# Another order of the prologue of a gated recurrent layer with ternary weights, on all engines and in its transfers

### Which function is being tuned?

```python
# x, v = ctx_2048: (8, 256, 512) f32; w_gate, w_up: (2048, 512); w_down: (512, 2048)
k = layernorm(x)
# wkv: a recurrence along the 256 tokens for each channel, w = -exp(time_decay), u = time_first
#   y_t = (A_t + exp(u + k_t) v_t) / (B_t + exp(u + k_t))
#   A_{t+1} = exp(w) A_t + exp(k_t) v_t ;  B_{t+1} = exp(w) B_t + exp(k_t)
x = x + tanh(g_xattn) * wkv(time_decay, time_first, k, v)
# bit_linear: weights and tokens quantised
#   wq = clip(round(w / mean|w|), -1, 1) * mean|w|       (mean over the whole matrix)
#   xq = round(x * 127 / max|x|) / 127 * max|x|          (max of each token)
h = layernorm(x)
a = bit_linear(h, w_up) * relu(bit_linear(h, w_gate)) ** 2
a = a * rsqrt(mean(a**2) + 1e-6) * subln_weight
out = x + tanh(g_ffn) * bit_linear(a, w_down)
```

### What was edited?

The same steps stand in another order in the prologue of all five lists, and the loads of the inputs and weights are issued in another order. The loop and the last part are as before. Some weight steps change the engine: `weight_abs` of (0, 0) and `weight_round` of (1, 1), (1, 2) and (1, 3) go to VectorE; `weight_round(0, 1)` and `weight_abs` of (1, 0), (2, 3) to ScalarE, `weight_round(2, 3)` too; `weight_round(2, 2)` to VectorE and `weight_round(1, 0)` to GpSimd; `weight_ternary` of (0, 1) and (2, 1) from ScalarE to GpSimd and of (1, 1) from GpSimd to ScalarE. `ln2_center(Batch(0), 0)` goes to GpSimd, `ln2_center(Batch(1), 0)` to ScalarE.

```diff
--- before.py
+++ after.py
@@ -311,26 +311,26 @@
                 sp.sem_inc(out_free[s], 16)
 
             load_x(Batch(0))
+            load_x(Batch(1))
+            load_w(0, 3)
             load_v(Batch(0))
-            load_x(Batch(1))
+            load_w(0, 1)
             load_w(0, 2)
-            load_w(0, 1)
             load_w(0, 0)
-            load_w(0, 3)
+            load_w(1, 2)
+            load_v(Batch(1))
+            load_x(Batch(2))
+            load_w(1, 0)
             load_w(1, 3)
-            load_v(Batch(1))
-            load_w(1, 2)
-            load_x(Batch(2))
             load_w(1, 1)
-            load_w(1, 0)
             load_w(2, 1)
             load_w(2, 0)
+            load_x_again(Batch(3))
+            load_w(2, 2)
             load_w(2, 3)
-            load_w(2, 2)
+            load_v_again(Batch(2))
+            load_v_again(Batch(3))
             load_subln()
-            load_x_again(Batch(3))
-            load_v_again(Batch(3))
-            load_v_again(Batch(2))
 
             for n in range(1, B - 2):
                 prev, fourth = Batch(n - 1), Batch(n + 3)
@@ -480,27 +480,27 @@
 
             turn_exp(Batch(0), 0)
             turn_exp(Batch(0), 1)
+            turn_exp(Batch(1), 0)
             weight_total(0)
-            turn_exp(Batch(1), 0)
             turn_y(Batch(0), 0)
             turn_y(Batch(0), 1)
+            turn_exp(Batch(1), 1)
             weight_total(1)
-            turn_exp(Batch(1), 1)
             turn_xq(Batch(0), 0)
+            turn_exp(Batch(2), 0)
+            turn_y(Batch(1), 0)
             gate_up(Batch(0), 0, 0)
+            turn_xq(Batch(0), 1)
             gate_up(Batch(0), 0, 1)
             weight_total(2)
-            turn_y(Batch(1), 0)
-            turn_xq(Batch(0), 1)
             gate_up(Batch(0), 0, 2)
             turn_y(Batch(1), 1)
             gate_up(Batch(0), 0, 3)
             gate_up(Batch(0), 1, 0)
-            turn_exp(Batch(2), 0)
             gate_up(Batch(0), 1, 1)
+            turn_xq(Batch(1), 0)
             gate_up(Batch(0), 1, 2)
             turn_exp(Batch(2), 1)
-            turn_xq(Batch(1), 0)
             gate_up(Batch(0), 1, 3)
             turn_q(Batch(0), 0, 0)
             gate_up(Batch(1), 0, 0)
@@ -683,59 +683,59 @@
             sc.wait_ge(param_exp, 5)
 
             exp_k(Batch(0))
-            weight_abs(0, 2)
+            weight_abs(0, 3)
             weight_abs(0, 1)
             invert_denom(Batch(0), 0)
-            weight_abs(0, 0)
-            weight_abs(0, 3)
             exp_k(Batch(1))
+            weight_abs(0, 2)
             invert_denom(Batch(0), 1)
+            weight_abs(1, 2)
+            weight_round(0, 1)
             weight_round(0, 2)
-            weight_abs(1, 2)
+            ln2_square(Batch(0), 0)
             weight_ternary(0, 2)
-            ln2_center(Batch(0), 0)
+            weight_abs(1, 0)
+            ln2_center(Batch(0), 1)
             weight_abs(1, 1)
-            ln2_square(Batch(0), 0)
-            weight_ternary(0, 1)
+            weight_abs(2, 1)
             invert_denom(Batch(1), 0)
-            ln2_center(Batch(0), 1)
-            weight_round(1, 0)
+            invert_denom(Batch(1), 1)
+            exp_k(Batch(2))
+            ln2_square(Batch(0), 1)
             ln2_quant(Batch(0), 0)
-            exp_k(Batch(2))
+            weight_ternary(1, 1)
             evict_xq(Batch(0), 0)
-            ln2_square(Batch(0), 1)
-            weight_round(1, 1)
-            invert_denom(Batch(1), 1)
+            weight_abs(2, 3)
             relu(Batch(0), 0, 0)
+            ln2_quant(Batch(0), 1)
+            ln2_center(Batch(1), 0)
+            square(Batch(0), 0, 0)
+            ln2_square(Batch(1), 0)
             relu(Batch(0), 0, 1)
-            weight_abs(2, 1)
+            evict_xq(Batch(0), 1)
             square(Batch(0), 0, 1)
-            square(Batch(0), 0, 0)
-            ln2_quant(Batch(0), 1)
+            relu(Batch(0), 0, 2)
             weight_round(2, 1)
-            evict_xq(Batch(0), 1)
-            relu(Batch(0), 0, 2)
-            ln2_square(Batch(1), 0)
             square(Batch(0), 0, 2)
-            weight_ternary(2, 3)
+            weight_round(2, 3)
             relu(Batch(0), 0, 3)
             ln2_center(Batch(1), 1)
             square(Batch(0), 0, 3)
+            relu(Batch(0), 1, 0)
+            weight_ternary(2, 0)
+            square(Batch(0), 1, 0)
+            sum_squares(Batch(0), 0)
+            ln2_quant(Batch(1), 0)
             ln2_square(Batch(1), 1)
-            relu(Batch(0), 1, 0)
-            sum_squares(Batch(0), 0)
-            square(Batch(0), 1, 0)
-            weight_ternary(2, 0)
             relu(Batch(0), 1, 1)
-            relu(Batch(0), 1, 2)
-            ln2_quant(Batch(1), 0)
+            evict_xq(Batch(1), 0)
             square(Batch(0), 1, 1)
             invert_denom(Batch(2), 0)
+            relu(Batch(0), 1, 2)
+            relu(Batch(0), 1, 3)
             square(Batch(0), 1, 2)
-            evict_xq(Batch(1), 0)
-            relu(Batch(0), 1, 3)
-            weight_ternary(2, 1)
             square(Batch(0), 1, 3)
+            weight_ternary(2, 3)
 
             for n in range(1, B - 2):
                 prev, b, nxt, third = Batch(n - 1), Batch(n), Batch(n + 1), Batch(n + 2)
@@ -1079,64 +1079,65 @@
             times_v(Batch(0), 1)
             scan(Batch(0), 1)
             numer_denom(Batch(0), 1)
+            weight_abs(0, 0)
             weight_scale(0)
+            ln1_stats(Batch(2))
+            times_v(Batch(1), 0)
+            residual(Batch(0), 0)
+            scan(Batch(1), 0)
+            residual(Batch(0), 1)
+            numer_denom(Batch(1), 0)
             weight_abs(1, 3)
-            times_v(Batch(1), 0)
-            scan(Batch(1), 0)
-            ln1_stats(Batch(2))
-            residual(Batch(0), 0)
-            weight_round(0, 1)
-            ln2_max(Batch(0), 0)
-            numer_denom(Batch(1), 0)
-            weight_abs(1, 0)
-            residual(Batch(0), 1)
+            times_v(Batch(1), 1)
+            scan(Batch(1), 1)
+            numer_denom(Batch(1), 1)
             weight_scale(1)
             gate_up_scale()
+            ln2_max(Batch(0), 0)
             ln2_scale_max(Batch(0), 0)
-            times_v(Batch(1), 1)
+            ln2_max(Batch(0), 1)
+            weight_round(1, 1)
             ln2_scale_recip(Batch(0), 0)
             ln2_scale_set(Batch(0), 0)
-            scan(Batch(1), 1)
-            numer_denom(Batch(1), 1)
-            ln2_max(Batch(0), 1)
             weight_abs(2, 0)
+            weight_abs(2, 2)
             ln2_scale_max(Batch(0), 1)
-            weight_abs(2, 2)
             ln2_scale_recip(Batch(0), 1)
-            weight_abs(2, 3)
+            residual(Batch(1), 0)
             ln2_scale_set(Batch(0), 1)
+            weight_round(1, 3)
+            weight_round(1, 2)
+            act_chunk(Batch(0), 0, 0)
+            ln2_max(Batch(1), 0)
             weight_scale(2)
-            act_chunk(Batch(0), 0, 0)
-            residual(Batch(1), 0)
+            weight_round(2, 0)
             act_chunk(Batch(0), 0, 1)
-            weight_round(2, 3)
+            residual(Batch(1), 1)
+            out_scale()
+            weight_round(2, 2)
+            act_chunk(Batch(0), 0, 2)
             ln1_stats(Batch(3))
-            act_chunk(Batch(0), 0, 2)
-            residual(Batch(1), 1)
-            weight_round(2, 0)
-            ln2_max(Batch(1), 0)
+            ln2_scale_max(Batch(1), 0)
+            ln2_scale_recip(Batch(1), 0)
+            times_v(Batch(2), 0)
             act_chunk(Batch(0), 0, 3)
-            out_scale()
-            ln2_scale_max(Batch(1), 0)
-            times_v(Batch(2), 0)
             scan(Batch(2), 0)
-            ln2_scale_recip(Batch(1), 0)
+            ln2_scale_set(Batch(1), 0)
+            abs_max(Batch(0), 0)
             act_chunk(Batch(0), 1, 0)
-            ln2_scale_set(Batch(1), 0)
+            q_max(Batch(0), 0)
             numer_denom(Batch(2), 0)
-            abs_max(Batch(0), 0)
+            q_recip(Batch(0), 0)
             act_chunk(Batch(0), 1, 1)
-            q_max(Batch(0), 0)
+            q_set(Batch(0), 0)
             ln2_max(Batch(1), 1)
-            q_recip(Batch(0), 0)
-            q_set(Batch(0), 0)
             times_v(Batch(2), 1)
+            ln2_scale_max(Batch(1), 1)
             act_chunk(Batch(0), 1, 2)
-            ln2_scale_max(Batch(1), 1)
+            act_chunk(Batch(0), 1, 3)
+            weight_ternary(2, 2)
             scan(Batch(2), 1)
             ln2_scale_recip(Batch(1), 1)
-            act_chunk(Batch(0), 1, 3)
-            weight_ternary(2, 2)
             numer_denom(Batch(2), 1)
             ln2_scale_set(Batch(1), 1)
             act_chunk(Batch(1), 0, 0)
@@ -1368,41 +1369,40 @@
             pool.memset(neg_round[:, :], -ROUND).then_inc(consts_set, 1)
             pool.wait_ge(halves_set, 1)
 
+            rstd1(Batch(0))
             narrow_ident()
-            rstd1(Batch(0))
```

(33 more changed lines are left out.)

### What does the profiler show before the change?

The page is one execution under the profiler, slowest core; times in us unless marked ns, Lnnn a source line. Parts: engine busy times, 40 slices in busy tenths (PEclk is TensorE's granted clock), DMA queues, the critical chain, the costliest instruction groups (busy, mean ns, idle before and its releaser), DMA issues.

```text
span 260.4 us, 4104 instructions
## 1 busy us (share of the span) xinstructions
PE 210.1 (81%) x1238; PEld 112.2 (43%) x1238; DVE 226.6 (87%) x376; ACT 234.3 (90%) x378; POOL 209.3 (80%) x281
## 2 busy tenths in 40 slices
PE   0112326596599989998999899989998999999985
PEld 0111212242245544554455445544654445444544
DVE  5888989999999999999999999999988866595681
ACT  5589999999999999999999999999999989798930
POOL 1305999989999988998899889989987899989720
PEclk9999999979999999999999999999999999999999
DMA  6999999240003012301140204010101010100112
GB/s 226 393 387 377 387 387 399 87 165 26 0 0 89 35 44 78 105 20 63 60 122 0 87 37 122 3 40 0 43 0 42 0 44 1 40 3 0 40 43 81
DMA packets 15637, 26.54 MB, mean 102 GB/s; under 512 B 896, under 2 KB 5376, under 8 KB 15488
## 3 DMA queue, kind: packets, MB, share of 16 engines
q1 hardware_dynamic: 15328, 26.22, 28.5%
q10 hardware_dynamic: 288, 0.07, 0.1%
HBM read 22.09 MB, written 4.19 MB: 101 GB/s over the span
## 4 chain that ended last, share of the span: by engine, by line
PE 64%; POOL 17%; DMA 5%; issue 4%; SPq 3%; DVE 3%; ACT 2%; POOLq 0%; DVEq 0%
PE ps_out L445 18%; PE ps_gu L405 18%; PE ps_gu L413 17%; PE ps_turn_q L431 5%; DMA v_in<-ctx_v 5%; POOL stage_b L1312 4%; POOL wu L1362 3%; SPq L288 3%; PE ps_y L375 2%; POOL ratio L1294 2%; PE ps_wkv L366 2%; POOL stage_b L1354 2%; POOL wg L1362 1%; ACT xq_t L610 1%; PE ps_turn_q L392 1%
## 5 line engine op out<-in xcount | busy, mean ns | idle before, releaser
L1312 POOL TENSOR_TENSOR stage_b<-stage_b,subln_b 128x512 f32<-128x512 f32 x63 | 80.1, 1290 | 0.6
L405 PE MATMUL ps_gu<-wg,xq_t 128*128 128x512 bf16 x256 | 67.4, 387 | 5.6 <-DVE stage_b L923 4.2
L413 PE MATMUL ps_gu<-wu,xq_t 128*128 128x512 bf16 x256 | 67.2, 386 | 1.3 <-POOL wu L1362 1.1
L445 PE MATMUL ps_out<-wd,stage_q 128*128 128x512 f16 x240 | 54.3, 379 | 0.4 <-DVE out_sb L1001 0.4
L923 DVE TENSOR_TENSOR stage_b<-ps_gu,relu_sq 128x512 f32<-128x512 f32 x64 | 43.6, 683 | 9.7 <-ACT relu_sq L642 7.5
L638 ACT ACTIVATE relu_sq<-ps_gu 128x512 f32<-128x512 f32 x64 | 37.8, 593 | 3.7 <-PE ps_gu L405 3.6
L642 ACT ACTIVATE relu_sq<-relu_sq 128x512 f32<-128x512 f32 x63 | 39.3, 628 | 0.6
L413 PEld LDWEIGHTS ps_gu<-wu,xq_t 128*128 128x128 bf16 x256 | 25.3, 100 | 33.2 <-issue 2.2
L928 DVE TENSOR_REDUCE am<-stage_b 128x1 f32<-128x2048 f32 x15 | 34.1, 2274 | 3.4 <-POOL stage_b L1312 3.4
L864 DVE TENSOR_TENSOR_SCAN hist<-decay_row,ps_wkv 128x1024 f32<-128x1024 f32 x16 | 36.5, 2279 | 0.2
L620 ACT ACTIVATE stage_q<-ps_turn_q 128x1024 f16<-128x1024 f16 x31 | 31.7, 1021 | 5.4 <-PE ps_turn_q L431 4.5
(11 more groups left out here) (111 smaller groups left out, 345.3 us busy)
## 6 DMA issues: line engine op xcount, KB each, us to landing
x_in<-x SPq DMA_DIRECT2D x8, 512.0 KB, 3.7
v_in<-ctx_v SPq DMA_DIRECT2D x8, 512.0 KB, 4.5
stage_a<-w_gate_t SPq DMA_DIRECT2D x4, 1024.0 KB, 11.9
stage_b<-w_up_t SPq DMA_DIRECT2D x4, 1024.0 KB, 14.1
out<-out_sb SPq DMA_DIRECT2D x15, 256.0 KB, 2.1
stage_q<-w_down_t SPq DMA_DIRECT2D x2, 1024.0 KB, 14.4
stage_a<-w_down_t SPq DMA_DIRECT2D x2, 1024.0 KB, 9.0
subln_b<-subln SPq DMA_DIRECT2D x1, 1024.0 KB, 12.4
```

What stands on the lines that cost most here:

```text
L405: last = pe.matmul(gate_bank(g)[:, :], xq_t[:, b.parity, k, s * P:(s + 1) * P], wg[:, k, j * CH:(j + 1) * CH], start=(k == 0), stop=(k == ...
L413: last = pe.matmul(up_bank(g)[:, :], xq_t[:, b.parity, k, s * P:(s + 1) * P], wu[:, k, j * CH:(j + 1) * CH], start=(k == 0), stop=(k == KT ...
L445: last = pe.matmul(ps_out[:, :], q_t[:, s, m, :], wd[:, m, :], start=(m == 0), stop=(m == IT - 1))
L1312: pool.tensor_tensor(act_g[:, s, c], act[:, s, c], subln_b[:, c], ALU.mult).then_inc(act_g_done, 1)
```

### How long did it take before?

| | before |
|---|---|
| median of three runs | 262.27 us |
| profiled execution: its time, its span | 262.24 us, 260.4 us |
| TensorE matmul busy | 210.1 us, 81% |
| VectorE busy | 226.6 us, 87% |
| ScalarE busy | 234.3 us, 90% |
| GpSimd busy | 209.3 us, 80% |
| chain that ended last | TensorE 64%, GpSimd 17%, DMA 5% |

### What was expected?

GpSimd was taken to bound the kernel until batch 2's division, TensorE from 81.37 us. Some 3.8 us of new waits against 2.1 us saved and about 1 us of gaps closed gave 0.6 us over 262.27: 262.9 us, range 260.6 to 265.2.

### What happened to the run time?

New time over old: 1.0078, so slower.

| | before | after |
|---|---|---|
| median of ten executions | 262.18 us | 264.61 us |
| lowest and highest | 261.78 and 262.4 | 262.43 and 265.15 |
| ratio of the means, 95% interval | | 1.0078 (1.0061 to 1.0096) |
| profiled execution: its time, its span | 262.24 us, 260.4 us | 262.72 us, 260.9 us |

The ten executions of the changed kernel are not spread about one value: 262.43, then 262.72 and 262.89, then seven from 264.13 to 265.15 us. Counting all 23 executions of it in this study: three at 262.1 to 262.43 us, in which the mean granted clock of TensorE was 1.0; eight at 262.7 to 263.01 us; eleven at 264.13 to 265.3 us; one at 267.22 us. In the second and the third group that clock was 0.993 or 0.994, and in the single one 0.986. The kernel before has the same sorts of clock (0.987 to 1.0), but its time stays at 261.64 to 262.9 us whichever it is.

A forecast was written before the change was run, and what follows sets the result against it.

The forecast's parts named there:

- the path foretold: Up to the division of batch 2: GpSimd's new waits outweigh its saved work, so that division ends roughly 0.6 us later.
- TensorE's 4 us of free time: TensorE, 62 to 72 us: over 4 us free, said to take in most of the first xq_t's slide.
- 3.8 us of new waits: GpSimd before the division of batch 2: waits for lost filler work, up scale, two up roundings and sum of squares.
- 2.1 us of work saved: GpSimd: loses two roundings of 1.98 us and gets one ternary pass of 1.89 us, 2.1 us less.
- 1 us of old gaps closed: GpSimd before the division of batch 2: about 1 us of its old gaps closed, set against the new waits.
- The up scale: Put behind batch 1's numerators: 38.7 to 39 us instead of 36.26, GpSimd running dry about 0.9 us before.
- the two up roundings of VectorE: Two up roundings come from VectorE near 50.5 us, a GpSimd wait of some 1.5 us.
- the sum of squares: Wanted by the first normalisation, it comes later on ScalarE, about 1 us more of waiting.
- The first xq_t: First transposed batch on TensorE: slides from 41.01 us to about 46 us.
- the sub-layer weight: In the new order of transfers it lands near 50 us, before its first use.
- the work of ScalarE and VectorE: Hardly changes in sum: abs, round and ternary pieces exchanged between them, worth about 0.1 and 0.3 us.
- The way to the other side: Waits fall into GpSimd's idle time, its 2.1 us reach batch 2's division in full: 260.2 us; chance of faster 0.36.

### Why the direction and the range were right, and the account behind them was not

**The main cause.** The changed kernel is slower because TensorE's clock falls to half where its matmuls are waited for. The new order puts the transposition of batch 1's first half ahead of a gate and up step of batch 0. TensorE stands idle for 2.17 us before it, the granted clock falls to 0.50, and the next gate and up groups take 1.89 and 1.54 us instead of 1.04 and 1.03. With nine matmuls whose result nobody reads put into that idle time, and no other change, the kernel took 261.97 us (ratio to the kernel before 0.9991, interval 0.9983 to 1.0), and no execution of eleven took over 262.13 us. The three of 23 executions of the changed kernel that had a mean clock of 1.0, and so no fall, took 262.1 to 262.43 us.

**How 0.5 and 2 us come of it.** The start of batch 2's transposition, right behind GpSimd's division, settles the time; from there to the end all take nearly as long. (In the fourth row unread matmuls were put into three idle stretches behind the one of 2.17 us, and that one was left as it is.)

| execution | transposition starts | measured time | rest |
|---|---|---|---|
| kernel before | 81.37 | 262.24 | 180.87 |
| changed, idle time filled | 81.10 | 262.0 | 180.90 |
| changed, one fall | 81.86 | 262.72 | 180.86 |
| changed, later idle times filled, one fall, second pass held up | 82.83 | 264.16 | 181.33 |
| changed, two falls, a rounding and both passes held up | 85.91 | 267.22 | 181.31 |

VectorE waits 0.76 and 1.20 us for what the half-rate matmuls delay, where with the idle time filled the first wait is gone and the second is 0.84 us. What that costs further depends on hundredths of a microsecond: if VectorE's two-pass clip of a down weight piece starts ahead of a GpSimd product, it takes 1.22 and 0.69 us (the execution of 262.72 us); if behind, up to 2.31 and 1.65 us (the one of 267.22 us), and batch 2's numerators, inversion and division all come later. The kernel before has a first pass of 2.27 us too, and it costs nothing there, since the division follows GpSimd's own steps without a wait. Of the rest, some 0.4 us more pass in the last two rows between the transposition and the next down projection, where TensorE has short gaps (in the third row the down projection starts 8.98 us behind the transposition, in the last two 9.36 and 9.34).

None of the eleven executions of 264.13 to 265.3 us was traced. They lie in two clusters, three at 264.13 to 264.36 us and eight at 264.93 to 265.3. The first is where the trace with the second pass alone held up lies, 264.16 us. An estimate with both held up: 262.72 us, 1.5 us for the passes and 0.45 us for the longer rest are 264.7 us, 0.2 to 0.6 us under the second cluster. What is shown is that these executions all have a lower mean clock and are gone when the idle time is filled, and that the passes are held up in two traces of neighbours; that the passes make all the difference in the eleven is argued. Their mean clock of 0.993 or 0.994 is that of the execution of 262.72 us with its one fall, so it is not a longer or a second fall that sets them apart.

The longest one, 267.22 us, lost 2.1 us earlier as well, by 56 us, to a longer half-rate start and a rounding of 2.94 us instead of 1.58. That is hardly what the eleven have: its mean clock is 0.986, of two falls, and filling the idle time ahead of 63.7 us, which leaves that earlier stretch as it is, took all the long ones away. It is not quite ruled out for a single one, for with unread matmuls in all idle stretches from 55 to 74 us one of eleven executions still took 264.5 us, at a mean clock of 0.994.

**The direction, the range.** 262.9 us was predicted, with a range to 265.2; the median is 264.61 us. The change was slower and within the range, but not by the path foretold, and so by luck: the sum was 1.7 us too low, and it had no fall of the clock and no lengthened instruction in it. In a second series of ten the median was 262.91 us, right at the forecast, as more of its executions happened to fall into the lower groups.

**The step that failed.** It was said that the first transposed batch comes later, and that TensorE's 4 us of free time between 62 and 72 us take that in. The free time was the trouble: it was taken as a reserve, and the clock fell in it. Of the 10 us, TensorE was busy 5.66 before and 7.14 after, so it was not idle for longer in sum; the idle time was laid elsewhere, and half-rate matmuls now lay on the chain. The Trainium skill, page "TensorE: Matmul & The Clock Gate", section "What's actually happening", says that the gate follows how busy TensorE has been and does not start anew with a kernel, so that the place of a transition differs between executions. In this case the place hardly varied: in four of the five traced executions the fall came within 0.1 us of 64 us, and in the fifth, whose work was late, at 57 and 67 us. What varied was whether it came, for three of 23 executions had none by their mean clock of 1.0.

**The sum for GpSimd.** It was predicted that some 3.8 us of new waits stand against 2.1 us of work saved and 1 us of old gaps closed, for a division of batch 2 that comes 0.6 us later (these terms give 0.7). It came 0.45 us later (79.18 against 78.73 us), which looks like a hit and is none: 0.78 us of that is a wait for ScalarE behind the half-rate matmuls, and with the idle time filled the division came at 78.46 us, 0.27 us earlier than before. The single waits were over-sized. The up scale was put at 38.7 to 39 us and came at 38.24; GpSimd waited 0.40 us for it, not 0.9, and 0.39 us in the kernel before; for the two up roundings of VectorE, priced at 1.5 us, and the sum of squares, priced at 1, it did not wait at all. What was left out took their place: GpSimd's own instructions grew longer. The division of batch 1 took 3.36 us instead of 2.33 to 2.37, a `kappa` step 2.41 instead of 1.33, two clips of up weights 4.72 instead of 3.75, a small variance step 1.05 instead of 0.19. These four add up to some 3.9 us; each overlaps a rounding pass of VectorE (at 40.40, 47.42, 51.57 and 54.58 us), of which it has five now instead of three:

```profile
40.53 3.36 POOL L1295 TENSOR_TENSOR ratio<-ratio 128x1024 f32<-128x1024 f32 x1
...
47.53 2.41 POOL L1287 TENSOR_SCALAR kap<-kap_cube,c_gu 128x2 f32<-128x2 f32 x1 [0.18 <-POOL kap_cube L1283]
...
50.18 4.72 POOL L1363 TENSOR_SCALAR wu<-stage_b 128x2048 bf16<-128x2048 int16 x2
54.98 1.05 POOL L1261 TENSOR_SCALAR ve<-ssq 128x1 f32<-128x1 f32 x1
```

The kernel before pays this too, at other instructions, which are shorter by some 1.8 us in the changed one (an inverse root of 1.52 us takes 0.71, a first `kappa` step of 0.68 us 0.19, the eight products up to 81 us 10.5 in place of 11.0). The net is some 2.1 us, as much as the work that GpSimd lost, so its busy time stayed at 209.5 us (209.3 before). That VectorE's passes are what lengthens them is read from the overlap; no run here moves a single rounding back.

**What held.** The first xq_t came at 44.88 us (about 46 was said), the sub-layer weight landed near 50 us (issued at 44.59, 5.7 us to landing) and was no hindrance, and the work of ScalarE and VectorE was the same in sum (234.2 and 226.2 us busy, against 234.3 and 226.6). The way to the other side, 260.2 us by GpSimd's full 2.1 us, was not there even without the fall: 261.97 us.

**The transfers.** They belong to the order of the engines. With the new transfers alone the old kernel took 272.1 us, and with the old transfers the changed kernel took 271.49 us, and the longest wait for a transfer is then ScalarE's, 6.9 or 9.9 us for a single gate piece.

### What carries over to other kernels?

Idle time of TensorE is not free to be moved about: before a step is put ahead of another on it, look at what the step waits for and at which matmuls stand right behind, since the clock may fall there. Where a step must wait, unread matmuls into a free bank are a cheap test, and here the cure: 1.9 us of them brought the median from 264.61 us (262.91 in the second series) to 261.97, and the spread from 3 us to 0.4. Work moved from GpSimd to VectorE is not saved where the two hold each other up; count GpSimd's instructions by their new durations, not by their number. And a kernel whose executions fall into groups wants ten of them or more and the clock of each: two series of ten of this one had medians of 264.61 and 262.91 us, and one profile shows one group.

### What did the runs show that was not expected?

- A fall of the clock came in a stretch where TensorE was busy most of the time: 7.32 of 10 us from 52 to 62 us, then one idle stretch of 2.17 us. With 0.41 us left of that stretch none of eleven executions had it in a measure that costs time.
- One delay brings the next: in the longest execution, 267.22 us, a longer half-rate start of TensorE made VectorE wait 0.33 us for the sum of the down weights, its rounding then took 2.94 us instead of 1.58, TensorE stood idle for 2.13 us, the clock fell at 56.6 us, and fell again ten microseconds later.
- TensorE's first gate and up groups take 1.67 and 1.03 us in one execution and 1.86 and 1.91 us in another, in a stretch where the record of the granted clock says 1.00: by these durations the start of matmul work has a half-rate stretch of its own, and its length varies.
- Whether VectorE starts 0.08 us ahead of GpSimd's instruction or 0.04 us behind it goes with 2.05 us of VectorE's time.
- The kernel before has falls too, near 52 us in the profiled one, with a mean clock down to 0.987, and its time doesn't follow them (261.64 us at 0.987, 262.4 us at 1.0): there GpSimd ends last, and TensorE isn't waited for.
